# Masks of two feed-forward choices spread over partitions by DMA through device memory instead of TensorE products

**Profiler page.** The page is one execution under the profiler, slowest core; times in us unless marked ns, Lnnn a source line. Parts: engine busy times, 40 slices in busy tenths (PEclk is TensorE's granted clock), DMA queues, the critical chain, the costliest instruction groups (busy, mean ns, idle before and its releaser), DMA issues.

```text
span 959.4 us, 21144 instructions
## 1 busy us (share of the span) xinstructions
PE 915.7 (95%) x8718; PEld 728.6 (76%) x8718; DVE 680.6 (71%) x1960; ACT 418.5 (44%) x840; POOL 285.1 (30%) x565
## 2 busy tenths in 40 slices
PE   7989999999999999999999999999999999999996
PEld 4658885799766886599966698569985679857996
DVE  5897888664588787865378777877547867786742
ACT  2447445332244844433235573443324466444331
POOL 4112163103611235211442124520152212531025
PEclk8999999999999999999999999999999999999999
DMA  5500000000000000000000000000000000000000
GB/s 176 233 8 2 1 5 6 2 1 1 12 10 4 2 1 8 3 2 1 4 10 12 1 2 3 7 1 2 1 6 7 2 1 2 1 1 2 1 1 12
DMA packets 7856, 13.38 MB, mean 14 GB/s; under 512 B 2288, under 2 KB 6512, under 8 KB 7280
## 3 DMA queue, kind: packets, MB, share of 16 engines
q1 hardware_dynamic: 7760, 12.04, 3.7%
HBM read 10.99 MB, written 1.05 MB: 13 GB/s over the span
## 4 chain that ended last, share of the span: by engine, by line
PE 83%; ACT 6%; DVE 5%; POOL 4%; issue 2%; DMA 1%; SPq 0%; POOLq 0%; ACTq 0%
PE banks L838 11%; PE banks L821 10%; PE banks L1013 6%; PE banks L913 6%; PE banks L961 5%; PE banks L847 5%; PE banks L1051 4%; PE banks L882 4%; PE banks L1003 3%; PE banks L991 3%; ACT big L387 3%; PE banks L977 3%; PE banks L984 3%; PE banks L828 2%; PE banks L930 2%
## 5 line engine op out<-in xcount | busy, mean ns | idle before, releaser
L574 DVE TENSOR_REDUCE top<-banks 128x8 f32<-128x960 f32 (+1 forms) x128 | 151.8, 1186 | 56.3 <-PE banks L828 25.8
L387 ACT ACTIVATE big<-banks 120x1024 f32<-120x1024 f32 (+1 forms) x128 | 129.6, 1024 | 120.2 <-PE banks L838 120.1
L316 POOL TENSOR_TENSOR rstd<-mean_var,powers 128x1 f32<-128x1 f32 x128 | 24.6, 192 | 518.0 <-DVE mean_var L549 517.9
L575 DVE TENSOR_TENSOR big<-banks,top 128x960 f32<-128x960 f32 (+1 forms) x128 | 152.5, 1191 | 4.4
L838 PE MATMUL banks<-const,big 128*120 128x128 f32 (+1 forms) x1024 | 136.3, 278 | 1.7 <-DVE big L575 1.3
L838 PEld LDWEIGHTS banks<-const,big 128*120 128x120 f32 (+1 forms) x1024 | 113.8, 141 | 21.6 <-issue 11.7
L821 PE MATMUL banks<-extra,q_heads 32*128 32x512 f32 (+1 forms) x384 | 107.7, 636 | 3.6 <-ACT extra L392 1.2
L317 POOL TENSOR_TENSOR rstd<-rstd,powers 128x1 f32<-128x1 f32 x128 | 72.7, 568 | 10.0
L847 PE MATMUL banks<-big,v_ones 128*32 128x128 f32 (+1 forms) x1536 | 59.4, 278 | 10.5 <-ACT big L387 10.3
L913 PEld LDWEIGHTS banks<-xT,weights 128*128 128x128 f32 x512 | 67.3, 192 | 2.1
L913 PE MATMUL banks<-xT,weights 128*128 128x128 f32 x512 | 67.5, 275 | 0.0
(11 more groups left out here) (192 smaller groups left out, 1692.1 us busy)
## 6 DMA issues: line engine op xcount, KB each, us to landing
weights<-weights_dram SPq DMA_DIRECT2D x1, 2048.0 KB, 16.3
weights<-weights_dram SPq DMA_DIRECT2D x1, 1801.0 KB, 11.0
weights<-weights_dram SPq DMA_DIRECT2D x1, 1410.0 KB, 19.4
x_in<-x_dram SPq DMA_DIRECT2D x16, 64.0 KB, 1.8
const<-c_dram SPq DMA_DIRECT2D x2, 512.0 KB, 9.7
out_dram<-xl SPq DMA_DIRECT2D x16, 64.0 KB, 1.5
const<-c_dram SPq DMA_DIRECT2D x1, 770.0 KB, 7.3
raw_rows<-rows_dram SPq DMA_DIRECT2D x3, 256.2 KB, 6.2
```

Source lines behind the costliest of these rows:

```text
L387: act.activation(probs[s][0:keys, :], banks[s][0:keys, :], ACT.Exp, scale=scale)\
L574: link(dve.tensor_reduce(largest, sc, AX.X, ALU.max))
L575: dve.tensor_tensor(shifted[s][:, 0:8 * keys].rearrange("p (i j t) -> p i j t", i=2, j=4), sc, largest.unsqueeze(3).to_broadcast([128, 2, ...
```

**Starting point.**

| what | number |
|---|---|
| median of three runs | 963.54 us |
| profiled execution: its time, its span | 961.22 us, 959.4 us |
| mean granted TensorE clock | 0.993 |
| TensorE matmul (PE) busy | 915.7 us, 95%, 8718 instructions |
| VectorE (DVE), ScalarE (ACT), GpSimd (POOL) busy | 71%, 44%, 30% |
| PE share of the chain that ended last | 83% |
| spread products of the experts (L930) | 256, busy 19.2 us, 219 ns each |
| spread products of the last block (L1041) | 64, busy 6.2 us, 219 ns each |
| PE idle ahead of them | 2.0 us and 1.0 us |
| VectorE products that read them | L648: 32, 1220 ns each; L724: 16, 690 ns each |

**Computes.**

```python
# layer 0: two of 16 experts a token, inner width 63 (+ a "time" part), outputs chained by a normalised sum
scores = softmax(xt @ gate_w.T); top_w, top_i = top_k(scores, 2)
def step(y, packed):                       # over the 16 experts, in order
    out = _lmlp(xt, W1, b1, W3, b3, W2, b2)   # silu(x W1 + b1) * (x W3 + b3), then W2, b2
    z = _lresnet(y, out, wt[:, None])         # z = y + w * out, divided by its hyperbolic length
    return jnp.where(hit[:, None], z, y), None
# then a shared expert in the same way

# layer 1: one of 4 experts a token
expert_idx = argmax(x @ W_router)
h = gelu(einsum('th,ehi->tei', x, W1) + b1)          # H 128, I 512
y = einsum('te,tei->ti', onehot(expert_idx), h) @ Wo + bo + x
y = layer_norm(y)
```

**Patch.** The transposed masks are stored to a small tensor in device memory and loaded back with one row going to many partitions. The experts' spread (bf16) lands in the upper half of each half of `kept`, the tile that VectorE then writes in place; the last block's lands in `fspread`. Both are issued by SyncE, whose steps now follow an order of their own. The transposition of the experts' masks moves ahead of the second half of the first projection (`e.h1b`), through bank 1, and the norms no longer wait for `kept`. The constants `sel` and `sel4` are gone. The orders of all engines are new. VectorE's products read the masks from SBUF.

```diff
@@ constants
-CONST16 = [("ident", 128), ("ones", 128), ("pick", 8), ("sel4", NF * 128), ("bias_q", T), ("causal_q", T), ("bias_k0", 16 * T), ("bias_k1", 16 * T),
-           ("sel", 16 * 128)]
+CONST16 = [("ident", 128), ("ones", 128), ("pick", 8), ("bias_q", T), ("causal_q", T), ("bias_k0", 16 * T), ("bias_k1", 16 * T)]
@@ orders: all four strings new, and one for SyncE
+    "sp":
+        "012300112233012300112203312301230011223301230011220331230123001122330123001122033123012300112233012300112233"
+        "0123",
@@ tiles
+        spread = [a.bitcast(BF16).rearrange("p (j h x) -> p j h x", j=2, h=2)[:, :, 1, :] for a in kept]
...
+        fspread = [a.bitcast(BF16) for a in part_of(big, 1536, 256)]
@@ SyncE
-            for first in range(0, B, SLOTS):
...
+                def masks_out():
+                    sp.wait_ge(ev["maskT"][s], nth(n, "maskT"))
+                    for u in range(2):
+                        sp.dma_start(choice[s, u], mT[s][u:32:2, :]).then_inc(masks_sent[s], 16)
+
+                def masks_in():
+                    sp.wait_ge(masks_sent[s], 32 * (n // SLOTS) + 32)
+                    for u in range(2):
+                        sp.dma_start(spread[s][64 * u:64 * u + 64, :, :],
+                                     choice[s, u].rearrange("(j c) t -> j (c t)", j=2).partition_broadcast(64)).then_inc(masks_here[s], 16)
...
+                def chosen_out():
+                    sp.wait_ge(ev["fmT"][s], nth(n, "fmT"))
+                    sp.dma_start(chosen[s], mT[s][0:NF, :]).then_inc(fmask_sent[s], 16)
+
+                def chosen_in():
+                    sp.wait_ge(fmask_sent[s], 16 * (n // SLOTS) + 16)
+                    sp.dma_start(fspread[s], chosen[s].rearrange("e t -> (e t)").partition_broadcast(128))\
+                        .then_inc(fmask_here[s], 16)
...
+                return {"x": next_x, "masks.out": masks_out, "masks.in": masks_in, "ctx": next_ctx, "chosen.out": chosen_out,
+                        "chosen.in": chosen_in, "out": store}
+
+            walk("sp", steps, {})
@@ ScalarE
-                    act.activation(mT[s][:, :], b[s][0][:, 0:64].bitcast(BF16), ACT.Copy).then_inc(ev["maskT"][s], 1)
+                    act.activation(mT[s][:, :], b[s][1][:, 0:64].bitcast(BF16), ACT.Copy).then_inc(ev["maskT"][s], 1)
...
                     act.wait_ge(ev["sums"][s], nth(n, "sums"))
+                    act.wait_ge(ev["kept"][s], nth(n, "kept", 1))
@@ VectorE
-                    dve.wait_ge(ev["spread"][s], nth(n, "spread", j))
-                    dve.tensor_tensor(kept[s][:, 1024 * j:1024 * j + 1024], banks[s][:, :], hid[s], ALU.mult)\
+                    dve.wait_ge(masks_here[s], 32 * (n // SLOTS) + 32)
+                    dve.tensor_tensor(kept[s][:, 1024 * j:1024 * j + 1024], spread[s][:, j, :], hid[s], ALU.mult)\
...
-                    dve.wait_ge(ev["fspread"][s], nth(n, "fspread"))
-                    dve.tensor_tensor(fT[s].rearrange("p (e t) -> p e t", e=NF), b[s][0].rearrange("p (e t) -> p e t", e=NF),
+                    dve.wait_ge(fmask_here[s], 16 * (n // SLOTS) + 16)
+                    dve.tensor_tensor(fT[s].rearrange("p (e t) -> p e t", e=NF), fspread[s].rearrange("p (e t) -> p e t", e=NF),
@@ TensorE
                 def hidden(name, bias, j, free, done):
-                    if free is not None:
+                    if free == "maskT":
+                        pe.wait_ge(ev["maskT"][s], nth(n, "maskT"))
+                    elif free is not None:
...
                 def flip_masks():
-                    pe.wait_ge(ev["hidden"][s], nth(n, "hidden", 0))
                     pe.wait_ge(ev["masks"][s], nth(n, "masks"))
-                    pe.transpose(b[s][0][:, 0:64].bitcast(BF16), mk[s][:, :], k16("ident")).then_inc(ev["mflip"][s], 1)
-
-                def spread(j):
-
-                    if j == 0:
-                        pe.wait_ge(ev["maskT"][s], nth(n, "maskT"))
-                        pe.wait_ge(ev["hidden"][s], nth(n, "hidden", 1))
-                    else:
-                        pe.wait_ge(ev["kept"][s], nth(n, "kept", 0))
-                    for c in range(8):
-                        last = pe.matmul(b[s][c // 4][:, 128 * (c % 4):128 * (c % 4) + 128],
-                                         k16("sel")[:, 128 * (8 * j + c):128 * (8 * j + c) + 128], mT[s][:, :],
-                                         start=True, stop=True)
-                    last.then_inc(ev["spread"][s], 1)
+                    pe.wait_ge(ev["shared"][s], nth(n, "shared"))
+                    pe.transpose(b[s][1][:, 0:64].bitcast(BF16), mk[s][:, :], k16("ident")).then_inc(ev["mflip"][s], 1)
 
                 def norms():
                     pe.wait_ge(ev["square"][s], nth(n, "square"))
-                    pe.wait_ge(ev["kept"][s], nth(n, "kept", 1))
+                    pe.wait_ge(ev["hidden"][s], nth(n, "hidden", 1))
...
-                def spread_chosen():
-                    pe.wait_ge(ev["fmT"][s], nth(n, "fmT"))
-                    for e in range(NF):
-                        last = pe.matmul(b[s][0][:, T * e:T * e + T], k16("sel4")[:, 128 * e:128 * e + 128], mT[s][:, :],
-                                         start=True, stop=True)
-                    last.then_inc(ev["fspread"][s], 1)
```

More of the change, by code:

```diff
@@ L67 @@
             "v1", "xT1", *attention(1, "q", "probs", "oraw", "probs", "oraw", "oT"), "mlp_act",
-            "xT2", "gexp", "shared_silu", "silu", "silu", "maskT", "square", "sumsT", "outsT", "time_part", "lks", "lvs",
+            "xT2", "gexp", "shared_silu", "maskT", "silu", "silu", "square", "sumsT", "outsT", "time_part", "lks", "lvs",
             "xT4", "gate_exp", *attention(2, "q", "v", "probs", "oraw", "probs", "oraw", "oT"),
@@ L77 @@
            "kv1", "xflip1", "qkv1", *attention(1, *2 * ("scores", "flipped", "mixed"), "oflip", "oflip"), "mlp", "ymlp",
-           "xflip2", "gate", "h1", "h1", "h3", "h3", "mflip", "spread", "spread", "sums", "norms", "outs", "experts", "lkv", "lkv",
+           "xflip2", "gate", "h1", "mflip", "h1", "h3", "h3", "sums", "norms", "outs", "experts", "lkv", "lkv",
            "xflip4", "qkv2", *attention(2, *2 * ("scores", "flipped", "mixed"), "oflip", "oflip", "y"),
            "xflip5", "lq", *attention(3, *2 * ("scores", "flipped", "mixed"), "oflip", "y"),
-           "xflip6", "flogits", "fflip", "fspread", "fh", "fy"],
+           "xflip6", "flogits", "fflip", "fh", "fy"],
 }
@@ L96 @@
     "pool":
-        "012301230123000001121010121322213332323301230123000111222333012301230000011012101231221323332233012301230001"
-        "112223330123012300000111012012312221333322330123012300011122233301230123000010121010123212132332323301230123"
-        "00122133",
+        "012301230123000100021132102122132132333301230123000111222333012301230010001210121321202132323333012301230001"
+        "112223330123012300010210103121212021323233330123012300011122233301230123000102101031212120213233233301230132"
@@ L100 @@
+        "00211233",
     "act":
[L101 to L104, removed]
@@ L105 @@
-        "012301302212301330013322213311202230100203311101203312122003113322013322020132312031230312301032101302213023"
-        "001320112023133122033011021323002011132202013132300213103021213032021001023101320122031133003231223311202203"
-        "010303112121003312122003131322013322020132312031233013201030211320213323",
-    "dve":
[L109 to L115, removed]
@@ L116 @@
-    "pe":
[L117 to L126, removed]
@@ new lines @@
+        "001011232332001122330120132012300102312120330113220303121020132130230013210010213011203322002133101132233022"
+        "133201023011322100211303322010313210202313103221332031023012031120231302001112322010123200331201230130021113"
+        "223230013331220013132012013203200313120010232113210322031320031112330223301102003121212030213103322010313210"
+        "202313102312303231200310213120231302001113222010132020331201231030012113223302013312230013312021013230203103"
+        "102010231121320220331300213231103223132010013102132002213103322010313120203213103212332031023012031120231302"
@@ new lines @@
+        "001113222010123020331210231030021121323203013312230013132021013230203013012100213211320230231300312321103223"
+        "312010201031132200211303322010313210202313102312332130023012031120233123",
+    "dve":
+        "012301023123012301200112032210331230312031200311022001021331100200322011333101201020223303032103121212112322"
+        "130231303321302313020013112022310332011322033001203112210332100032111032220112333201320300120113212023133230"
+        "132013002110302210330211102320200311310232122013303010203101213121201232203231303321302313020013112022313300"
+        "211320233100203112210332100032111032221012333201320300120113221023133230132013002113001220033121102032200113"
+        "132203122031030323101001321211201232203231303313202313020013112022313300211322033100203112210332100032111032"
```

(66 more changed lines are left out.)

**Forecast.** The prediction took TensorE to bound the kernel, busy for 915.7 of 959.4 us. It summed 963.5 - 21 (products and waits) + 2 (unhidden trips) + 4 (last trip) = 948 us, between 937 and 962.

**Outcome.** The kernel now needs 1.0% more time.

The changed kernel takes 971.32 us (median of four runs, 969.04 to 976.07) against 962.17 us before (median of four): the ratio is 1.0103, with a 95% interval of 1.0076 to 1.013. It is about 9 us slower, where 15.5 us less was forecast (948 from 963.5 us). The profiled execution has a span of 968.8 us at a mean granted clock of 0.978 (before: 959.4 us, 0.993).

A forecast was written before the change was run, and what follows sets the result against it.

The forecast's parts named there:

- minus 21 us: TensorE's queue: 320 mask-spreading products in experts and last block taken out, 18 us, plus some 3 us of waits.
- the 3 us of waits ahead of them: TensorE standing just ahead of the spread products; some 3 us saved, since masks no longer need the banks free.
- The trip takes 1.5 to 2 us out and 4 to 6 us back: Experts' masks through device memory: 6 to 8 us each, mostly hidden behind three other sequences; 2 us allowed.
- The clock stays at 0.99: Whole kernel: TensorE granted clock of 0.99, nearly always at 2.4 GHz; no clock term in the sum.
- The last trip adds 4 us at the end: Last sequence's last block: nothing left to hide its trip; about 4 us of DMA replace 0.24 us of products.
- The rival: Experts' 16 trips: late ones stall TensorE's fixed order, some 1.5 us each, 948 + 24 = 972 us; slower 0.16.

**Why the prediction was wrong.**

The main cause. The kernel became slower (971.3 us against 962.2 us, ratio 1.0103) because it works in other fixed orders on the engines, made to hide the masks' trip through device memory, and with those orders TensorE pauses more and runs at the 1.2 GHz level for longer. With the same work on every engine, no spread products and no trips, the old orders took 951.2 us and the new ones 978.5 us. Of these 27.3 us, 5.3 us remain when each run's time is multiplied by its mean granted clock (called the time at full clock); 22 us are clock. In the profiled executions TensorE was idle for 57.1 us in the changed kernel and 43.7 us before, and spent 37.5 us at the 1.2 GHz level against 10.2 us, worth 12 to 14 us.

The account of the change, in times at full clock: 953.2 us before; -12.5 us for the products taken out; +5.3 us for the new orders; +3.5 us for the trips; 949.5 us after. The change is a gain of 3.7 us there. The clock's share went from 962.2 - 953.2 = 9.0 us to 971.3 - 949.5 = 21.8 us, 12.8 us more, and that decides. In plain time the same three steps read -9.7, +27.3 and -7.2 us: putting the trips in gave clock back, for a reason that stays open. If instead half of TensorE's busy time in the halved stretches (those at the 1.2 GHz level) is taken off each profiled span, the terms are -12.7, +7.4 and +3.0 us and the gain is 2.3 us: the same picture, with sizes that are good to some 2 us.

- *TensorE bounds the kernel, and what leaves its queue leaves the time: minus 21 us.* The queue time of the products was sized about rightly: 18 us counted, 15.7 to 17.7 us found in busy time once the clock is allowed for. But with the products left out, nothing in their place and all orders kept, the gain was 9.7 us in time and 12.5 us at full clock, not 21 us. TensorE stood idle for 48.0 us instead of 43.7 us: so part of the products had filled time in which the next step was not ready anyway, and the 3 us of waits ahead of them came back at other steps. A busy share of 95% did not mean that each microsecond of work was on the path.
- *The trip takes 1.5 to 2 us out and 4 to 6 us back, and is hidden but for 2 us.* Right: 2.2 us and 4.0 us to landing for the experts, and the trips cost 3.5 us at full clock. But the hiding was priced at nothing. With the old orders and both trips the kernel took 1075.8 us, and VectorE waited 143 us for masks, so a reordering was the price of hiding; that this one is the cheapest was not tested. This is the step that failed: the sum allowed 2 us for trips that stay visible and held no term for the new orders of all engines, though the diff named them, and it left the clock where it was. The runs showed 27.3 us in its place, 5.3 us of them at full clock. The DMA page of the Trainium skill (DMA: Bandwidth & Descriptors, Rules for kernel authors) advises to issue a transfer early, compute, and wait late; by that rule, the trace agrees that most of the latency disappears (15.2 us of VectorE's waiting instead of 143 us), but the runs here show a cost of the early issue that the rule does not speak of.
- *The clock stays at 0.99.* This was read from the profile of before and kept for the kernel after. It was 0.972 to 0.980 after, 0.965 to 0.972 with the new orders and no trips, and 0.985 to 0.996 with the old orders and no products. The Trainium skill (TensorE: Matmul & The Clock Gate, What's actually happening) says that the clock is set by how busy TensorE has been recently; by that rule, the trace agrees: at 140 to 160 us TensorE is busy for 15.0 of 20 us in the changed kernel and in the one with new orders and no trips, and the level falls from 157 us on in the first and from 149 us on in the second, while with the old orders, products or not, it is busy for 18.9 us there and the level stays at 2.4 GHz.
- *The last trip adds 4 us at the end.* Not seen as such: the last sequence's masks took 4.5 us from issue to VectorE, but TensorE worked on another sequence meanwhile. From the last choice of an expert to the end is 25.8 us with the trips and 27.3 us without them, against 19.2 us before, so the longer end came with the orders and not with the trip.
- *The rival: one late trip holds up all four sequences, 972 us.* Its time is what was measured, but by luck: its mechanism is not what happened. No wait of TensorE is put down to an arriving mask, and the kernel without trips took 978.5 us.

What stays open. That pauses make the clock fall was not tested by a change of the pauses alone; it rests on where the clock falls. It falls at passages from the experts to the second self-attention in the profiled executions of all four kernels with the new orders, and there in neither of the two with the old orders and no trips. With the old orders and only the last block's trip (1008.5 us) it falls after 53 us only where the last blocks wait for that trip. Against it stands that the kernel with the old orders and no products spent 23.9 us at the 1.2 GHz level in its first 110 us, in a run of 954.5 us, where the kernel before spent 10.2 us, and that the kernel with the new orders and no trips has more halved time than the changed one (58.0 us against 37.5 us) with less idle time (54.5 us against 57.1 us), which is not explained. Twelve small products of zeros ahead of eight transposes did not settle it: that kernel took 965 to 967 us in two runs and 981 us in two. Nor did the old order of the first four sequences' start alone: 973.3 us, with halved stretches that came later instead. The new place of the masks' transposes, the new orders and, in the pair without trips, the load of the unused constants were changed together and were not told apart.

**What to carry to other kernels.**

When a change needs a new fixed order of work to hide a latency, the order is a term of the sum: run the removal alone with the old order, and the new order alone without the latency, before crediting or blaming the transfer. Beside each time note the mean granted clock; their product roughly tells lost clock from lost work, and here it turned a slowdown of 9 us into a gain of 3.7 us and a clock loss of 12.8 us. A look at the sum of TensorE's waits, before and after, belongs to every new order: here the named waits went from 34.1 to 46.2 us, spread over many steps.

**What the runs showed of the hardware.**

- Time multiplied by mean granted clock is much steadier than time: 952.2 to 953.3 us for four runs of one program whose times go from 964.9 to 980.7 us. A core that is 94% busy on TensorE differed by 1.6% from run to run with its granted clock (0.971 to 0.988).
- In the changed kernel the level fell at 157 us, with TensorE busy for 15.0 us of the stretch 140 to 160 us and no single pause above 1.2 us in it: many short pauses, not one long one. In the kernel with the old orders and no products it was low for 3.4 us at 106 us, around one pause of 2.4 us, while the kernel before had a pause of 2.0 us at 102 us and kept its level.
- A halved stretch that is avoided early can come back later: with 10.2 us in place of 23.9 us in the first 65 us, the total over the profiled execution was the same 37.5 us.
- A broadcast of 256 KB from device memory to 64 partitions lands 4.0 us after its issue, 128 KB to 128 partitions after 3.0 us, and a store of 4 KB after 2.2 us; VectorE's product of 128 x 1024 takes the same 1.22 us whether it reads the masks as f32 from PSUM or as bf16 from SBUF.
